# Sharing the copies of attention values between two issuing engines, and moving constants, expert weights and the last scatters

## The diff under test

Of the first layer's nine spreads SyncE issues five and ScalarE four in every step (in the last group, which has one image left, two and one of three); of the second layer's, in five steps. ScalarE issues its part right behind its copy of the values. The constants for the first step are put ahead of all other loads, the token weights first on ScalarE's queue, and SyncE waits for them before it loads the weights needed later. Two of the five splits of weights go from step 1 to step 0. The experts' weights are loaded whole in step 24 behind the last expansion of values, instead of in pieces from step 20 on. The last two tiles, instead of one, are scattered from SBUF. The last norm has five operations a batch instead of six.

```diff
-PIECES = 4
-PIECE = EXPERT_COLS // PIECES
-WEIGHT_PIECES = {}
-for i, at in enumerate((0, 1, 2, 2, 3, 3, 4, 4)):
-    WEIGHT_PIECES.setdefault(LOOP_END + at, []).append((i // PIECES, i % PIECES))
+SHARED_STEPS = (2, 3, GROUPS - 1, GROUPS, GROUPS + 1)
...
+        def spread_v(eng, l, step, lag, eng_is_sync=True):
+            images = LAST_ROWS // SEQ if step == GROUPS - 1 + lag else IPG
+            places = [(h, b) for h in range(3) for b in range(images)]
+            half = -(-len(places) // 2) if shared(step, l) else len(places)
+            for h, b in places[:half] if eng_is_sync else places[half:]:
+                eng.dma_start(vrep[l][SEQ * h:SEQ * (h + 1), b], vs[l][SEQ * b:SEQ * (b + 1)]).then_inc(AB[l]["vrep"], 16)
+
+        def shared(step, l):
+            return l == 0 or step in SHARED_STEPS
...
         def attention_sp(sp):
             sp.dma_start(pat[0], patches[:, 0:1].rearrange("p o (t r) -> p (o t) r", r=ROWS)).then_inc(pat_loaded[0], 16)
-            sp.dma_start(tokw, tok_w).then_inc(tokw_loaded, 16)
-            sp.dma_start(pat[1], patches[:, 1:2].rearrange("p o (t r) -> p (o t) r", r=ROWS)).then_inc(pat_loaded[1], 16)
             for dst, src in consts[0::2]:
                 sp.dma_start(dst, src).then_inc(consts_loaded, 16)
-            for dst, src in late_consts[0::2]:
+            sp.wait_ge(consts_loaded, 16 * len(consts))
+            sp.dma_start(pat[1], patches[:, 1:2].rearrange("p o (t r) -> p (o t) r", r=ROWS)).then_inc(pat_loaded[1], 16)
+            for dst, src in late_weights:
                 sp.dma_start(dst, src).then_inc(late_loaded, 16)
...
-                    spread_v(0)
+                    spread_v(sp, 0, step, 0)
...
-                    spread_v(1)
+                    spread_v(sp, 1, step, 2)
...
+                if step == GROUPS + 2:
+                    pool.wait_ge(AB[0]["v"], 3)
+                    pool.wait_ge(AB[1]["v"], 1)
+                    pool.wait_ge(AB[0]["y"], 2)
+                    pool.wait_ge(pat_low, len(to_split))
+                    for e in range(RAW):
+                        pool.dma_start(raw[e][:], expert_w[:, e]).then_inc(expert_loaded[e], 16)
...
                     A.activation(vs[0][0:ROWS], Lb[0][0:ROWS, 0:DIM], ACT.Copy).then_inc(AB[0]["vs"], 1)
+                    if shared(step, 0):
+                        act.wait_ge(AB[0]["vs"], s + 1)
+                        if past(s):
+                            act.wait_ge(AB[0]["vx"], s)
+                        spread_v(act, 0, step, 0, False)
...
                     A.activation(vs[1][0:ROWS], Lb[2][0:ROWS, 0:DIM], ACT.Copy).then_inc(AB[1]["vs"], 1)
+                    if shared(step, 1):
+                        act.wait_ge(AB[1]["vs"], s - 1)
+                        if past(s - 2):
+                            act.wait_ge(AB[1]["vx"], s - 2)
+                        spread_v(act, 1, step, 2, False)
...
-                    if at == TILES - 1:
-                        pool.wait_ge(y_copied, TILES)
+                    if at is not None and at >= TILES - 2:
+                        pool.wait_ge(y_copied, at + 1)
                         src = yb[at % 2][:]
```

More of the change, by code:

```diff
@@ L57 @@
 LOOP_END = GROUPS - 2
-PIECES = 4
-PIECE = EXPERT_COLS // PIECES
-WEIGHT_PIECES = {}
-for i, at in enumerate((0, 1, 2, 2, 3, 3, 4, 4)):
-    WEIGHT_PIECES.setdefault(LOOP_END + at, []).append((i // PIECES, i % PIECES))
-assert PIECE * PIECES == EXPERT_COLS
+SHARED_STEPS = (2, 3, GROUPS - 1, GROUPS, GROUPS + 1)
 def program(nc, patches, tok_w, tok_b, pos, a_wqk, a_wv, a_wo, b_wqk, b_wv, b_wo, ln1, ln2, router,
@@ L257, in program @@
                   (eio[:], expert_iota), (base_row[:], base_rows)]
-        late_consts = [(wo[0], a_wo), (win[0:ROWS], window), (wqk[1], b_wqk), (wv[1], b_wv), (ln1c[:], ln1),
-                       (cosT, rope_cos), (sinT, rope_sin), (hm4b, headmask4b), (rotm, rotate), (wo[1], b_wo), (cau[0:ROWS], causal),
-                       (ln2w[0:ROWS], ln2), (routw, router), (rb[:], region_base),
+        late_weights = [(wo[0], a_wo), (wqk[1], b_wqk), (wv[1], b_wv), (cosT, rope_cos), (sinT, rope_sin), (rotm, rotate),
+                        (wo[1], b_wo), (ln2w[0:ROWS], ln2)]
+        late_consts = [(win[0:ROWS], window), (ln1c[:], ln1), (hm4b, headmask4b), (cau[0:ROWS], causal),
+                       (routw, router), (rb[:], region_base),
                        (thr[:], thresholds), (tid[:], tile_ids), (bef[:], before), (cstep[:], col_step),
@@ L268, in steps @@
                 if s == 1:
-                    eng.wait_ge(late_loaded, 16 * len(late_consts))
+                    eng.wait_ge(late_loaded, 16 * len(late_weights + late_consts))
                 body(s, s % 2, s)
@@ L279, in split_count, with spreads @@
             return g - EMBED_FIRST + 1 + len(to_split)
+        def spread_v(eng, l, step, lag, eng_is_sync=True):
[6 more added lines that the diff above has]
+            return l == 0 or step in SHARED_STEPS
+        def spreads(n):
+            return 144 * n if not isinstance(n, int) or n < GROUPS else 144 * (GROUPS - 1) + 48 * (LAST_ROWS // SEQ)
         def live(step, lag):
@@ L346, in expand_v @@
             def expand_v(l, n):
-                pool.wait_ge(AB[l]["vrep"], 144 * n)
+                pool.wait_ge(AB[l]["vrep"], spreads(n))
                 if past(n - 1):
@@ L355, in expand_v, with low_weights @@
                                 ALU.mult).then_inc(AB[l]["vx"], 1)
+            def low_weights(first, end):
+                for i in range(first, end):
+                    w, w_parts = to_split[i]
+                    pool.wait_ge(pat_high, i + 1)
+                    P.tensor_tensor(w_parts[1][:], w, w_parts[0][:], ALU.subtract).then_inc(pat_low, 1)
             def low_x(l, n):
@@ L373, in body @@
                     expand_v(1, s - 2)
+                if step == GROUPS + 2:
[5 more added lines that the diff above has]
+                        pool.dma_start(raw[e][:], expert_w[:, e]).then_inc(expert_loaded[e], 16)
                 if live(step, 0):
                     low_x(0, s + 1)
+                if step == 0:
+                    pool.wait_ge(tokw_loaded, 16)
+                    low_weights(0, 2)
                 if live(step, 3):
@@ L405, in body @@
                 if step == 1:
[L406 to L409, removed]
+                    low_weights(2, len(to_split))
                 if step is None or EMBED_FIRST <= step + 2 < GROUPS:
@@ L413, in body @@
                                     ALU.subtract).then_inc(pat_low, 1)
[L414 to L421, removed]
                 if step is not None and step >= LOOP_END:
@@ L430, in attention_act @@
         def attention_act(act):
+            act.dma_start(tokw, tok_w).then_inc(tokw_loaded, 16)
             for dst, src in consts[1::2]:
                 act.dma_start(dst, src).then_inc(consts_loaded, 16)
-            for dst, src in late_consts[1::2]:
+            for dst, src in late_consts:
                 act.dma_start(dst, src).then_inc(late_loaded, 16)
@@ L558, in body @@
                     copy_ot(0, Lb[0], s)
+                if step == 0:
+                    act.wait_ge(tokw_loaded, 16)
                 if step == 1:
                     act.wait_ge(ln_folded, 2 * KT)
-                    for w, w_parts in to_split:
-                        A.activation(w_parts[0][:], w, ACT.Copy).then_inc(pat_high, 1)
+                for w, w_parts in {0: to_split[:2], 1: to_split[2:]}.get(step, ()):
+                    A.activation(w_parts[0][:], w, ACT.Copy).then_inc(pat_high, 1)
                 if step is None or EMBED_FIRST <= step + 2 < GROUPS:
@@ L978, in program @@
         rows_in = y_in + y_placed + y_fetched[0:2]
-        rows_in_first = [0] * 3 + [16 * ((TILES - 1 - i) // 4 + 1) for i in range(4)] + [16 * ((TILES - 1 - i) // 4 + (i < (TILES - 1) % 4)) for i in range(2)]
+        rows_in_first = [0] * 3 + [16 * ((TILES - 1 - i) // 4 + 1) for i in range(4)] + [16 * ((TILES - 3 - i) // 4 + 1) for i in range(2)]
         yrow = raw[1][:, 0:YRING * 4 * DIM].rearrange("p (i k g d) -> p i k g d", i=YRING, k=2, d=DIM)
@@ L982, in program @@
         stats, mvs = sb("stats", [128, BATCHES, 2, 6]), sb("mvs", [128, BATCHES, 2, 2])
-        lnv, root, ve, tq, uq, inv, off = (sb(n, [128, BATCHES, 2, 1]) for n in ("lnv", "root", "ve", "tq", "uq", "inv", "off"))
+        lnv, root, tq, uq, inv, off = (sb(n, [128, BATCHES, 2, 1]) for n in ("lnv", "root", "tq", "uq", "inv", "off"))
         cidx = [sb(f"cidx{i}", [128, 1], u32) for i in range(4)]
@@ L1065, in split @@
                     h, l = (x[:, e % RING * EXPERT_COLS:(e % RING + 1) * EXPERT_COLS] for x in (high, low_))
-                    pool.wait_ge(expert_loaded[e % RAW], 16 * (e // RAW + PIECES))
+                    pool.wait_ge(expert_loaded[e % RAW], 16 * (e // RAW + 1))
                     if e >= RING:
@@ L1137, in _ @@
                 attention_act(act)
-                act.wait_ge(expert_loaded[0], 16 * PIECES)
```

(17 more changed lines are left out.)

## The computation

```python
h = tok(x) @ W.T + b + pos
h = layernorm(h + attention_window(h) @ Wo)             # layer 0, 16 heads of 16
r = h + attention_causal(rope(rmsnorm(h) @ Wqk), v) @ wo # layer 1, values of 8 heads used by 16
n = rmsnorm(r)
w, e = top2(softmax(n @ router))                        # 2 of 8 experts per token
r = r + sum_k w[k] * (silu(n @ gate[e[k]]) * (n @ up[e[k]])) @ down[e[k]]
out = layernorm(r)
```

## Where the time went without the edit

| | |
|---|---|
| median of 3 runs | 912.65 us (909.16 to 915.57) |
| profiled execution | 912.74 us, its span 911.0 us |
| TensorE busy (matmul) | 830.6 us, 91% of the span |
| VectorE, ScalarE, GpSimd busy | 523.2, 349.9, 533.5 us |
| steady steps of the first half | projections of the first layer begin at 109.86 us and, 15 steps later, at 397.98 us |
| first matmul of the experts | 511.82 us |
| granted clock, mean | 0.956 of full speed |

### One profiled run, no edit

One profiled execution on the slowest core, in us unless ns is written; L12 is line 12 of the kernel. 1 busy time (PEld: TensorE's weight loads), 2 busy tenths in 40 slices (PEclk: granted clock), 3 DMA queues, 4 the chain that ended last, 5 costly groups with the idle time before them and its releaser, 6 DMA issues.

```text
span 911.0 us, 20636 instructions
## 1 busy us (share of the span) xinstructions
PE 830.6 (91%) x6131; PEld 753.8 (83%) x6132; DVE 523.2 (57%) x1435; ACT 349.9 (38%) x942; POOL 533.5 (59%) x510
## 2 busy tenths in 40 slices
PE   5779999999999999999763599999999999999986
PEld 4668998999989999998653499999999999999952
DVE  1456667777677776775654554545545554545527
ACT  1434565656656566654444211111121111112115
POOL 2354565666665766655565698644647377784151
PEclk8889999999999999999895699999999999999998
DMA  6111222222222222212253634314140134443137
GB/s 206 44 46 52 57 76 66 67 66 78 66 72 65 67 78 61 76 51 84 71 175 103 200 145 156 145 39 150 35 153 26 35 126 156 138 152 93 58 92 248
DMA packets 61654, 88.23 MB, mean 97 GB/s; under 512 B 19477, under 2 KB 49482, under 8 KB 60852
## 3 DMA queue, kind: packets, MB, share of 16 engines
q1 hardware_dynamic: 47904, 41.26, 16.1%
q0 software_dynamic: 11216, 45.02, 14.6%
q10 hardware_dynamic: 2500, 1.52, 0.6%
HBM read 51.27 MB, written 22.80 MB: 81 GB/s over the span
## 4 chain that ended last, share of the span: by engine, by line
PE 79%; SPq 5%; issue 5%; DMA 4%; DVE 3%; POOL 3%; ACT 1%; ACTq 0%; POOLq 0%; DVEq 0%
PE L L788 7%; PE X L1294 5%; PE Y L813 4%; PE X L1295 4%; PE X L1296 4%; SPq L300 4%; PE L L1296 4%; PE L L1295 4%; PE L L1294 4%; PE X L813 4%; PE L L1318 4%; PE L L765 4%; PE Y L1295 3%; PE Y L1294 3%; PE Y L1296 3%
## 5 line engine op out<-in xcount | busy, mean ns | idle before, releaser
L1224 DVE CAST act_high<-L 128x512 fp32r<-128x512 f32 x86 | 53.7, 624 | 167.0 <-PE L L1318 167.0
L1069 POOL TENSOR_TENSOR w_high<-raw,nil 128x5376 fp32r<-128x5376 f32 x7 | 64.0, 9148 | 76.3 <-PE L L1296 76.3
L363 POOL TENSOR_TENSOR ot_low<-work,ot_high 128x216 fp32r<-128x216 f32 x44 | 24.9, 566 | 126.5 <-ACT ot_high L493 126.5
L1294 PE MATMUL L<-w_high,act_high 128*128 x301 | 92.0, 306 | 0.0
L352 POOL TENSOR_TENSOR work<-work 108x768 f32<-108x768 f32 x44 | 69.2, 1574 | 37.5 <-DMA work<-work 36.3
L1296 PE MATMUL L<-w_high,act_low 128*128 x301 | 85.4, 284 | 0.0
L788 PE MATMUL L<-work 128*128 128x108 f32 x616 | 81.1, 285 | 4.4 <-ACT xt_high L463 3.0
L1295 PE MATMUL L<-w_low,act_high 128*128 x301 | 85.0, 283 | 0.0
L1071 POOL TENSOR_TENSOR w_low<-raw,w_high 128x5376 fp32r<-128x5376 f32 x7 | 82.8, 11824 | 0.5
L788 PEld LDWEIGHTS L<-work 128*128 128x128 f32 x616 | 75.5, 199 | 8.6 <-ACT xt_high L463 6.2
L1145 ACT ACTIVATE sg<-Y 128x384 f32<-128x384 f32 x43 | 21.1, 491 | 148.4 <-PE Y L1296 148.4
(11 more groups left out here) (229 smaller groups left out, 2396.4 us busy)
## 6 DMA issues: line engine op xcount, KB each, us to landing
raw<-in_expert_w POOLq DMA_DIRECT2D x6, 2688.0 KB, 9.1
work<-work SPq DMA_DIRECT2D x396, 36.0 KB
work<-in_patches SPq DMA_DIRECT2D x22, 324.0 KB, 3.1
xa<-expert_rows_in SPq DMA_DIRECT2D x43, 128.0 KB, 2.1
raw<-in_expert_w POOLq DMA_DIRECT2D x8, 672.0 KB, 5.9
yt<-expert_rows_out POOLq DMA_DIRECT2D x42, 128.0 KB, 2.4
raw<-token_rows_out POOLq DMA_DIRECT2D x18, 256.0 KB, 4.6
expert_rows_out<-rr SPq DMA_DIRECT2D x22, 128.0 KB, 1.7
```

The source lines that it names most:

```text
L1069: P.tensor_tensor(h, raw[e % RAW][:], nil[:].to_broadcast([128, EXPERT_COLS]), ALU.add).then_inc(high_part, 1)
L1224: V.tensor_copy(high, src).then_inc(high_done, 1)
L1294: T.matmul(ps, x[0], w_high, start=start, stop=False)
```

## Timing with the edit

Change in run time: +11.6%.

The changed kernel takes 1017.56 us (median of 4 runs, 1009.97 to 1024.15) against 910.9 us for the kernel before on the same chip: 1.116 times as long, 95% interval 1.107 to 1.126. The forecast was 938 us, 912 to 954 us. The direction was right, the size was not.

A forecast was written before the change was run, and what follows sets the result against it. The prediction took TensorE to bound the first half from the sixth to the twenty-first step, at 19.2 us a step. Its terms summed to 912.7 + 51 - 23 = 940 us; it predicted 938 us, 8 times in 10 between 912 and 954 us.

The forecast's parts named there:

- That the issues hold ScalarE, and with it TensorE, about 2.7 us a step: Steps 6 to 21: four spread issues on ScalarE delay the copy before the value product; TensorE idles about 2.7 us each.
- The rival by which the issues overlap ScalarE's compute, for 890 us: The values' product isn't held and only the gains are left, about 890 us; faster by over 1% was given 0.14.
- That this idle time is all a hole costs: First half's steps: the loss was counted as TensorE's idle time alone, about 2.7 us a step, with nothing given back.
- The forecast's term of 46 to 49 us for the hole alone: Seventeen or eighteen first-half steps, each with about 2.7 us of TensorE idle time: +46 to +49 us.
- That the second layer's issues in two shared steps cost 4 us: Shared steps 3 and 21: the second layer's four issues on ScalarE add some 4 us.
- That fewer issues on SyncE would shorten the drain by 10 us: In the drain, fewer issues on SyncE in three chains give a gain of 10 us.
- That later loads of the experts' weights shorten the spreads' landing, for some 7 us: Drain: spreads land in 2.21 us without the experts' weights, 5.20 us beside them; three landings give some 7 us.
- That constants in front give 2 us and the two unfetched tiles 4 us: Start: constants land perhaps 2 us earlier; end: last scatter goes about 4 us earlier without a store and fetch.

## Afterwards

### Why the prediction had the direction right and the size wrong

The main cause of the loss is the four DMA issues that ScalarE now makes in every step between its copy of the first layer's values and a copy that TensorE waits for. With these issues added alone to the kernel before, the time went from 912.5 to 1003.2 us; with them taken out of the changed kernel (all but those in five shared steps), it went from 1017.6 to 924.1 us.

- **That the issues hold ScalarE, and with it TensorE, about 2.7 us a step: held.** One issue takes 0.74 us on ScalarE (0.71 us on SyncE), four with their gaps 3.25 us, and TensorE's hole is 2.75 us, up to 2.97 us in a steady step. The rival by which the issues overlap ScalarE's compute, for 890 us, fell: its next operation started 0.05 us behind the last issue.
- **That this idle time is all a hole costs: the step that failed.** The sum had 2.7 us a step for the hole and nothing for TensorE's clock. A steady step went from 19.2 to 24.9 us, not to 21.9 us. With the hole filled by matmuls whose result nobody uses, a step took 22.16 us and the granted clock stayed at 1.00, where in the changed kernel it was 0.75 to 1.00 from step to step. Over fifteen steps that splits the loss: (22.16 - 19.2) x 15 = 44 us for the hole, and (24.9 - 22.16) x 15 = 41 us for the clock that the hole lets fall. The forecast's term of 46 to 49 us for the hole alone was close for the steps that it covers; the clock was missing from the sum. In its lower level, 1.2 GHz (granted clock 0.50), the first layer's 24 score matmuls take 3.76 us, in the upper, 2.4 GHz (1.00), 1.99 us. The Trainium skill, TensorE: Matmul & The Clock Gate, section "A second HAM failure mode: psum-queue depth-cycling", tells of a kernel in which frequent small idle gaps between matmul groups make the clock move between these two levels. This case's trace agrees: the mean clock of neighbouring steps is 0.81, 0.75, 1.00 and 0.93.
- **That the second layer's issues in two shared steps cost 4 us: too small.** With the sharing in five steps as the only sharing, TensorE waited 2.6, 3.6 and 3.7 us in steps 3, 21 and 22 behind four second-layer issues on ScalarE, where it waited 0.3 to 0.4 us without any sharing. Step 22 was not in the sum.
- **That fewer issues on SyncE would shorten the drain by 10 us: for the sharing wrong in sign.** With the sharing in five steps as the only sharing, the kernel took 27.9 us more than without any (924.1 against 896.2 us). In its profile the drain, from step 20 to the first expert matmul, was 119.0 us against 104.9 us, and step 5 began 10 us later. GpSimd waited 1.2 us less for spreads, but TensorE had the two holes of steps 21 and 22, and its matmuls in the drain took 77.0 instead of 69.9 us, at a granted clock of 0.76 instead of 0.82. Taking issues from SyncE to put them on ScalarE opened holes here too, and the clock fell with them. The other fewer issues, three spreads a layer instead of nine for the last group with its one image, were not tried alone.
- **That later loads of the experts' weights shorten the spreads' landing, for some 7 us: shown only in part.** Without any sharing the drain was 8.9 us shorter than before (104.9 against 113.8 us), and GpSimd's wait for spreads in it 2.3 us against 11.9 us. But the landing on the chain fell from 4.21 to 2.03 us in step 20 and only from 4.21 to 3.89 us in step 22, and 7.4 us of the waits that went were for spreads issued behind or among the last group's, which are twelve fewer in this kernel. That the 8.9 us are near the 7 us forecast does not show that they come from the later loads.
- **That constants in front give 2 us and the two unfetched tiles 4 us: held in sign, not tried alone.** Without sharing step 5 began 3.8 us earlier, and the experts' half with the end, which also has the shorter last norm, took 396.4 instead of 399.2 us. All parts of the change but the sharing gave 16.3 us together (912.5 to 896.2 us), the last group's fewer spreads among them, against the 13 us that the forecast had for constants, landings and tiles.

So the sum missed by 41 us for the clock in the steady steps, and by the early steps and the drain, where the issues on ScalarE opened holes and the clock fell too, and where the forecast had booked a gain. Against the kernel without any sharing, the changed kernel lost 14.9 us before step 5 and 18.1 us in the drain. Against the kernel before, in the profiled executions, the early steps lost 11.0 us and the drain 9.2 us, and the rest of the 102.7 us is the steady steps' 85.4 us less 2.9 us at the end.

The Trainium skill, DMA: Bandwidth & Descriptors, section "Issuing engines are not separate DMA queues", says that issuing from several engines saves only the sequencer's time for the issue. The trace shows this time and the other side of it: SyncE, whose eighteen issues took 14.31 us of a step of 19.2 us, issues four fewer, and ScalarE spends 3.25 us on these four ahead of a copy that in the kernel before ended only 0.4 us before TensorE used it (at 114.83 and 115.24 us).

### What to carry to other kernels

Before moving DMA issues to a compute engine, read off the timeline what stands behind them in that engine's program order, and how much later the next engine may get it; the issue time beyond that slack is lost in every step. Where TensorE was hardly idle (here 18.72 us busy in a step of 19.12 us), price a new hole twice, once by its length and once by the matmuls behind it at half the clock, and check the second by filling the hole with work that is thrown away. A bundle should be taken apart: here its other parts, without the sharing, made the kernel 1.7% faster than before.

### What the runs showed of the hardware that was not expected

With one hole of 2.75 to 2.97 us in each step, and TensorE otherwise busy, the mean granted clock of fifteen steps was 0.86 instead of 1.00, and it fell unevenly: a step at 0.75 (27.68 us) was followed by one at 1.00 (22.16 us), with the same instructions in both:

```profile
120.89:494.39 373.50, 331.46 (x2580) 308.55 (x2580) 206.78 (x662) 178.52 (x526) 188.07 (x211) 0.86 0.19 53
```

Adding three matmuls a step whose result nobody uses made the changed kernel 42.9 us faster, a gain of 4.2%.
